# Second expert weights kept in SBUF and addressed by a register of TensorE, in a fused attention and mixture-of-experts kernel

## What was changed

Each expert's second weights are loaded once into an SBUF tensor `w2all` for all 8 experts. The packed record loses its w2 part (578 to 322 KB) and gets a fifth buffer. TensorE reads the tile's expert from `tab` into a register of its own at each tile's first product, and the second product takes its weights at that register's address. SyncE's start of the tile loads no longer waits for w2. The row load of a tile now puts two consecutive rows of `zs` into one partition, where it had put rows p and p + 128, so one piece of the transfer holds two rows.

```diff
-W_B1 = FF + NC * D
+W_B1 = FF
-NW = 4
+NW = 5
...
+        w2all = sb("w2all", [128, NE, NC, D])
...
+        w2_in = sem("w2_in")
...
-        N_WPK = 16 * (NE + 3)
+        N_WPK = 16 * 3
...
             for e in range(NE):
-                sp.dma_start(wpk[e, :, FF:W_B1].rearrange("p (c d) -> p c d", c=NC),
-                             w2[e].rearrange("(c p) d -> p c d", p=128)).then_inc(wpk_done, 16)
+                sp.dma_start(w2all[:, e, :, :], w2[e].rearrange("(c p) d -> p c d", p=128)).then_inc(w2_in, 16)
...
-                sp.dma_start(zin[:, n % NZ, :, :], zs[bass.ds(row, TS)].rearrange("(h p) d -> p h d", p=128)
+                sp.dma_start(zin[:, n % NZ, :, :], zs[bass.ds(row, TS)].rearrange("(p h) d -> p h d", p=128)
                              ).then_inc(z_in[n % NZ], 16)
...
+            expert = {}
+
             def first_product(b, i):
...
+                if i % TH == 0:
+                    if i == 0:
+                        pe.wait_ge(w2_in, 16 * NE)
+                        pe.wait_ge(table_step, NTAB * (b + 1))
+                    expert[n] = pe.value_load(tab[0:1, b, 1, i // TH:i // TH + 1], min_val=0, max_val=NE - 1)
                 for c in range(CA):
...
                     for c in range(NC):
                         last = mm(y[:, 2 * 128:3 * 128], H[:, n % 2, c, h * 128:(h + 1) * 128],
-                                  wbuf[:, n % NW, FF + c * D:FF + (c + 1) * D], start=(c == 0), stop=(c == NC - 1))
+                                  w2all[:, bass.ds(expert[n], 1), c, :].squeeze(1), start=(c == 0), stop=(c == NC - 1))
```

## What the kernel has to compute

```python
x = x + tanh(g_xattn) * xattn(layernorm(x), ctx, ctx)        # 16 heads of 8
z = layernorm(x)                                             # 4096 tokens x 128
scores = z @ gate_w + gate_b                                 # 8 experts
topk_vals, topk_idx = top_k(scores, 2)
topk_probs = softmax(topk_vals)
combine_w = zeros((T, 8)).at[tok, topk_idx].add(topk_probs)
h = relu(einsum('td,edf->etf', z, w1) + b1[:, None, :])      # 128 -> 512
y = einsum('etf,efd->etd', h, w2) + b2[:, None, :]           # 512 -> 128
x = x + tanh(g_ffn) * einsum('te,etd->td', combine_w, y)
```

## Baseline

| | us |
|---|---|
| median of 3 runs (lowest, highest) | 508.17 (506.07, 510.29) |
| the profiled execution's own time | 506.01 |
| its span in the trace | 504.2 |
| TensorE (PE) busy | 418.4 (83%) |
| VectorE, ScalarE, GpSimd busy | 268.6, 284.4, 271.8 |
| DMA moved | 72.55 MB |
| weight loads `wbuf<-wpk` | 39 of 578.0 KB |
| row loads `zin<-zs` | 39 of 132.0 KB |

### One profiled run, no edit

One profiled execution on the slowest core, in us unless ns is written; L12 is line 12 of the kernel. 1 busy time (PEld: TensorE's weight loads), 2 busy tenths in 40 slices (PEclk: granted clock), 3 DMA queues, 4 the chain that ended last, 5 costly groups with the idle time before them and its releaser, 6 DMA issues.

```text
span 504.2 us, 12347 instructions
## 1 busy us (share of the span) xinstructions
PE 418.4 (83%) x4299; PEld 333.3 (66%) x4299; DVE 268.6 (53%) x1010; ACT 284.4 (56%) x848; POOL 271.8 (54%) x297
## 2 busy tenths in 40 slices
PE   0779889999899999998988777988589999999900
PEld 0455667667667667576756466977479899999800
DVE  1345667777677676776667553433422333233247
ACT  1277868778787778786856711423133444444334
POOL 8536319059498496793942801864755355554500
PEclk9979999999999999999989956998879999999965
DMA  3999999500000000000010052555538677778278
GB/s 74 240 359 410 412 392 216 104 12 14 23 12 23 25 12 23 13 13 29 8 33 14 33 179 81 175 167 168 173 117 251 197 218 233 239 217 247 90 231 280
DMA packets 48155, 72.55 MB, mean 144 GB/s; under 512 B 8054, under 2 KB 32638, under 8 KB 48094
## 3 DMA queue, kind: packets, MB, share of 16 engines
q1 hardware_dynamic: 43549, 62.32, 40.6%
q0 software_dynamic: 4544, 9.45, 5.3%
HBM read 41.83 MB, written 34.66 MB: 152 GB/s over the span
## 4 chain that ended last, share of the span: by engine, by line
PE 74%; issue 8%; DVE 5%; DMA 4%; ACT 3%; SPq 3%; POOL 1%; another core or an unknown queue 1%; DVEq 0%; POOLq 0%; ACTq 0%
PE S L740 7%; PE T L718 7%; PE O L740 7%; PE U L718 7%; PE S L624 6%; PE O L664 6%; PE O L654 6%; PE T L632 6%; PE S L614 5%; PE U L632 5%; ACT P L819 2%; DMA yg<-res 2%; DVE PT L1074 2%; PE E L673 2%; PE E L688 2%
## 5 line engine op out<-in xcount | busy, mean ns | idle before, releaser
L819 ACT ACTIVATE P<-S,nmax 128x120 f32<-128x120 f32 x512 | 135.2, 420 | 6.9 <-DVE nmax L1068 5.4
L959 POOL DMA_INDIRECT zs<-z,posu x64 | 63.2, 988 | 99.6 <-DVE posu L1147 81.0
L970 POOL DMA_INDIRECT res<-yo,dpos x78 | 75.0, 961 | 64.7 <-DVE yo L1231 56.6
L1068 DVE TENSOR_REDUCE nmax<-S 128x4 f32<-128x480 f32 x128 | 75.1, 649 | 37.4 <-PE S L624 32.3
L826 ACT COPY PT<-U 120x512 f32<-120x512 f32 x64 | 39.6, 619 | 52.9 <-PE U L632 51.7
L856 ACT ACTIVATE H<-T,wbuf 128x256 f32<-128x256 f32 x78 | 32.7, 471 | 62.5 <-PE T L718 45.0
L614 PE MATMUL S<-mb_r,I_r 128*128 128x480 f32 x128 | 65.3, 514 | 2.1 <-ACT P L819 1.9
L856 ACT ACTIVATE H<-U,wbuf 128x256 f32<-128x256 f32 x78 | 32.7, 471 | 51.7 <-PE U L718 37.3
L938 POOL TENSOR_SCALAR Kb<-Kt,hm 128x480 f32<-128x480 f32 x32 | 47.0, 1482 | 18.2 <-ACT Kt L840 18.2
L928 POOL TENSOR_SCALAR z<-X,mv,rstd 128x128 f32<-128x128 f32 x64 | 50.2, 791 | 3.0 <-POOL rstd L923 2.7
L1080 DVE RECIPROCAL orec<-O 128x128 f32<-128x128 f32 x32 | 30.6, 957 | 39.2 <-PE O L664 39.2
(11 more groups left out here) (161 smaller groups left out, 654.0 us busy)
## 6 DMA issues: line engine op xcount, KB each, us to landing
wbuf<-wpk SPq DMA_DIRECT2D x39, 578.0 KB
zs<-zero SPq DMA_DIRECT2D x1, 17952.0 KB, 60.2
zin<-zs SPq DMA_DIRECT2D x39, 132.0 KB
yg<-res SPq DMA_DIRECT2D x16, 256.0 KB, 4.2
wpk<-in_w SPq DMA_DIRECT2D x1, 2048.0 KB, 57.7
wpk<-in_w SPq DMA_DIRECT2D x8, 256.0 KB, 9.3
out<-X SPq DMA_DIRECT2D x16, 128.0 KB, 3.4
ctx_sb<-in_ctx SPq DMA_DIRECT2D x1, 1440.0 KB, 16.8
```

The costliest lines, as they stand in the source:

```text
L819: ins = nc.scalar.activation(P[:, n % 4, j, :], a[:, j * LK:(j + 1) * LK], ACT.Exp, bias=nmax[:, n % 4, j:j + 1])
L959: nc.gpsimd.indirect_dma_start(out=zs, out_offset=bass.IndirectOffsetOnAxis(ap=posu[:, F, k, i:i + 1], axis=0), in_=z2[:, F % 2, i, :], in ...
L970: nc.gpsimd.indirect_dma_start(out=res, out_offset=bass.IndirectOffsetOnAxis(ap=dpos[:, n % NDP, h:h + 1], axis=0), in_=yo[:, n % NYO, h, ...
L1068: v.tensor_reduce(nmax[:, n % 4, :], Sb[n % NHG][:, 0:HG * LK].rearrange("p (j k) -> p j k", j=HG), AX_X, ALU.max, negate=True).then_inc(m ...
```

## A guess before measuring

The prediction took TensorE to bound the expert stage, with idle time from 290 to 370 us. Row load, idle time, clock and register reads summed as 508.2 - 1 - 6.5 - 1.5 + 2 = about 501 us, range 489 to 522.

## Timing with the edit

New time over old: 1.0086, so slower.

The changed kernel takes 512.41 us (median, 510.08 to 515.49) against 508.18 us for the kernel before beside it. The ratio is 1.0086, 95% interval 1.0067 to 1.0106: about 4.2 us slower. The profiled execution of the changed kernel took 511.62 us, its span 509.8 us; that of the kernel before took 506.01 us, which is near the low end of its own spread. So a difference between the two traces is 1 to 2 us larger than the one between the medians. The ratios in this document leave out one execution, which took 1394 us where the other nine of its kernel took 510 to 514 us (the layout of the row load alone).

The account below looks back on a forecast made before the run.

Parts of the forecast that it names:

- What bounds the kernel in the stage: Expert stage, from 290 us on: TensorE bounds it, 40.00 of 40 us busy from 410 on; nothing is gained there.
- The idle time from 290 to 370 us: TensorE's 19.3 idle us, laid to crowded DMA engines; half of the remaining 13 returns, 6 to 7; clock 1 to 2.
- The first row load: Start of the expert stage: it waits behind 1610 KB, not 2312; saves at most 2 us, less 0.9 for the fifth issue.
- The register reads: 39 register loads in TensorE's queue, about 0.58 us each, mostly hidden behind queued products; 2 us charged.
- The strongest way to the other side: TensorE's queue doesn't run ahead, 39 x 0.58 = 23 us, or address arithmetic paces; near 522 us; slower by over 1%: 0.29.

## Review

### Why the prediction was wrong

The prediction was 501 us, a gain of 7 us; the kernel became 4.2 us slower (512.41 against 508.18 us). The main cause is the register read in TensorE's queue. Put alone into the kernel before, 39 reads whose value nobody used gave the ratio 1.0086 (1.005 to 1.0122), which is that of the whole change (1.0086, 1.0067 to 1.0106). The changed kernel with a fixed expert, so without read and without register address, gave 0.998 (0.9958 to 1.0003). Of the 11.4 us between forecast and measurement, 8 are a gain that did not come (6.5 for idle time, 1.5 for the clock), and 2 are reads that cost twice what was charged. The measured time lies inside the range given, 489 to 522 us, because that reached up to the case in which every read is exposed, which isn't what happened; the forecast direction was wrong.

- **What bounds the kernel in the stage.** Right. TensorE is full from 410 us on in both kernels, and every half tile there takes 1.87 us in both. Fewer bytes bring nothing there, and the read and the address arithmetic cost next to nothing there (0 to 0.6 us in 42 half tiles).
- **The idle time from 290 to 370 us comes from crowded DMA engines, and half of it, 6 to 7 us, comes back; with 1 to 2 us for the clock.** This is the step that failed most. With 10 MB less to move and a DMA share of 0.38 in place of 0.50 from 330 to 370 us, TensorE was idle for 13.8 us there, against 11.9 before, and for 13.4 us when the read was taken out as well; the granted clock there went from 0.87 to 0.85. The trace of the kernel before already spoke against crowded DMA engines: from 410 to 450 us their share was 0.76 and TensorE never idle, while in the stretch with the stalls it was 0.50. What stalls it is GpSimd: while 7 to 13 indirect scatters follow one another every 1.26 us, the engines that wait for TensorE start up to 7 us late. With a small operation between the scatters, the kernel before kept TensorE 39.66 of 41 us busy from 325 to 366 us, against 29.97, and at a higher DMA share; its time did not fall (1.005, 1.002 to 1.0079), as a later row of 13 scatters without such a gap stalled it in its place. The two waits of the chain of 4.79 us (an unknown queue) and 4.87 us ("issue") were put down to crowded transfers although no row tied them to one.
- **The first row load lands earlier for the smaller loads ahead of it, about 1 us net.** Right, and a little more: 1.6 us, from 10.3 to 8.7 us after the first weight issue.
- **The register reads: 0.58 us each, mostly hidden, 2 us in all.** The mechanism was right, the size was off by a factor of two. A read with its register operations holds the next product back for 0.64 us. 33 of the 39 are hidden behind queued products; 6 are not, 4.03 us in the trace of the changed kernel, and 7, 3.85 us, in that of the kernel before with the read alone. They are not hidden where TensorE has run dry: the first tile of a block, the tile behind it at the seam, and tiles that start in a stall or right behind it. The prediction saw a full stretch and a gap and charged the reads by the full stretch.
- **The strongest way to the other side.** Named rightly (reads that TensorE's queue doesn't hide) but priced for all 39, 23 us; it happened to 6 of them.

The sum then, as an estimate: about 4 us for exposed reads, perhaps 1 us for the layout of the row load (alone in the kernel before it gave 1.0026, 1.0005 to 1.0048), against 1 to 2 us for the fewer bytes. That the reads are the main cost is shown; that their place counts is seen in the traces, and with each read half a tile earlier the ratio was 1.0052 (1.0029 to 1.0075). In that trace only 1.6 us (0.3%) are exposed; where the rest of the 0.5% goes is open. So is how GpSimd's scatters hold up the other engines, and whether the read makes those stalls longer as well: in single traces the 14 half tiles that hold the stalls took 44.3, 49.1 and 48.0 us without a read and 48.7 to 49.2 us with one, which doesn't tell the two apart.

### What to carry to other kernels

A register read in TensorE's queue cost next to nothing here while that engine had work queued, and its full time (0.64 us) wherever the engine was waiting; count the places where it starts from empty, such as the start of a block and the step behind each stall, not the number of reads. Before a stall is charged to DMA, look whether the DMA share is high in it and what the one engine that goes on is doing: here fewer bytes left the stalls in place, and only a change of GpSimd's row of scatters moved them. A trace from the low end of a kernel's spread (506.01 us, median 508.18) exaggerates the difference to a trace from the middle of another's, and a stretch of stalls that takes 44.3 us in one trace and 49.1 in the next can't show a cost of 4 us: the medians of the kernels with and without the read did.

### What was unexpected of the hardware

Rows of back-to-back indirect scatters on GpSimd (0.96 us each, 1.26 us apart) held up all the other engines: ScalarE waited 9.09 us for a product that had been started 8.4 us before, and SyncE's queue too advanced in steps of 0.70 us from 365.9 to 370.8 us. In the longest stall TensorE stood idle for 3.35 us (361.20 to 364.55), and its granted clock was at the lower level of 1.2 GHz from 365.2 us on, for 10.2 us. That stretches the products that follow: 2.07 us for a first product's four pieces (at 372.06), in place of 1.13 us for the one at 358.21, at the full clock. With a gap of one 128x64 operation between scatters, so that a scatter came every 1.73 us, TensorE waited at most 1.3 us at a time from 325 to 366 us, VectorE and ScalarE at most 3.2 us, and the clock stayed at its full level there. What path the scatters block isn't shown by these runs; nor is it shown that the stalls are there when no profile is recorded, since every execution here has one.
